# Two tile tables for the experts: seven full tiles first, the last routing beside them

### Which function is being tuned?

```python
x = x + tanh(g_xattn[0]) * L0_attention(layernorm(x), ctx)
x = x + tanh(g_ffn[0]) * L0_experts(layernorm(x))     # below
x = x + tanh(g_xattn[1]) * L1_attention(layernorm(x), ctx)
x = x + tanh(g_ffn[1]) * L1_mlp(layernorm(x))

# L0_experts
logits = x @ router_w.T
top_v, top_i = jax.lax.top_k(logits, 2)
rw = softmax(top_v)
combine = zeros((T, 8)).at[arange(T)[:, None], top_i].add(rw)
h = gelu(einsum('th,efh->etf', x, w1) + b1)
y = einsum('etf,ehf->eth', h, w2) + b2
out = einsum('eth,te->th', y, combine)
```

### Which lines change?

The two blocks are now in one function and share their buffers. The table is written in two parts. In the last attention group, a first table lists seven full tiles, from the counts of the groups ahead of it; the second block starts on those. The last group's routing, its scatter, the eight fills and the second table (16 tiles) run in the second block beside them, and the load of the eighth tile waits for them. The folding of the layer 1 weights goes to group 1 of attention, and the eight key folds and eight value folds go between positions 15 and 65 of the plan, in one bank, the key folds as one fp32 matmul instead of three fp32r ones. The plan has 40 jobs: 23 tiles in a row, then the MLP groups. Group 0 is gathered after 15 tiles, as are groups 1 to 3, then 17, 19, 21 and 23.

```diff
+EARLY = EXPERTS - 1
+LATE = TILES - EARLY
 def tiles_before(g):
-    return 2 * (g + 1) + EXPERTS - 1
+    return EARLY + max(EXPERTS, 2 * (g + 1))

 class Plan:
-    JOBS = ([("tile", j) for j in range(18)] + [("mlp", 0), ("tile", 18), ("tile", 19), ("mlp", 1), ("tile", 20), ("mlp", 2),
-            ("tile", 21), ("tile", 22), ("mlp", 3), ("mlp", 4), None, ("mlp", 5), None, ("mlp", 6), None, ("mlp", 7)])
-    FIRST_PREPARED, LORA = 2, {(4, 3): 0, (6, 3): 1}
+    MLP_AT = (24, 26, 28, 31, 33, 35, 36, 39)
+    JOBS = [("tile", j) for j in range(TILES)] + [None] * (MLP_AT[-1] + 1 - TILES)
+    for g, p in enumerate(MLP_AT):
+        JOBS[p] = ("mlp", g)
+    FIRST_PREPARED, LORA = 11, {(13, 1): 0, (17, 0): 1}
+    RANK, POS, TOTAL, OPENED, START, LIES, ROWS, TABLE = 0, 1, 5, 6, 9, 10, 13, 14
+    FOLDS = {s: i for i, s in enumerate([*range(15, 52, 3), 59, 62, 65])}
...
 # first block, last attention group, TensorE
+                        if last and s == EARLY_TOTAL:
+                            pe.wait_ge(ranks_read, GROUPS - 1)
+                            totals(GROUPS - 1)
+                        if last and s == EARLY_START:
+                            places(1, CLOSINGS)
+                        if last and s == EARLY_ROWS:
+                            rows(1, CLOSINGS, EARLY, 2)
...
-                tail()
...
 # second block, TensorE
+                    def fold(i):
+                        g = i % GROUPS
+                        if i == 0:
+                            pe.wait_ge(t_table, 2)
+                            pe.wait_ge(ctx_back, 32)
+                        elif i <= GROUPS:
+                            pe.wait_ge(t_key_out, i)
+                        else:
+                            pe.wait_ge(t_val_out, i - GROUPS)
...
+                        if i < GROUPS:
+                            nc.tensor.matmul(att_ps[:, 0:GB * CTX], fold1[:, :], flat(ctx_one[0:CDIM, g * GB:(g + 1) * GB, :]),
+                                             start=True, stop=True).then_inc(t_key, 1)
+                        else:
+                            for b in range(GB):
+                                mm = nc.tensor.matmul(att_ps[0:CTX, b * DIM:(b + 1) * DIM], ctx_one[:, g * GB + b, :], wv1[:, :],
+                                                      start=True, stop=True)
+                            mm.then_inc(t_val, 1)
+                    route_turn()
+                    route_logits()
                     turn("tile", 0, 0)
                     turn("tile", 1, 1)
...
+                        if s == PLAN.RANK:
+                            route_ranks()
+                        if s == PLAN.TOTAL:
+                            pe.wait_ge(ranks_read, GROUPS)
+                            totals(GROUPS)
+                        if s == PLAN.START:
+                            places(2, OPENINGS)
+                        if s == PLAN.ROWS:
+                            rows(2, OPENINGS, LATE, 3)
+                        if s in PLAN.FOLDS:
+                            fold(PLAN.FOLDS[s])
...
 # second block, the DMA queue, in the order of the jobs
                         if kind == "tile":
                             if n + BUFS < TILES:
+                                if n + BUFS == EARLY:
+                                    sp.wait_ge(t_table, 2)
                                 sp.wait_ge(y_out, n + 1)
                                 load_w(n + BUFS)
                             store(n)
                             if n + BUFS < TILES:
+                                if n + BUFS == EARLY:
+                                    sp.wait_ge(filled, 16 * (BLANK // TILE + EXPERTS))
+                                    sp.wait_ge(scattered[GROUPS - 1], 16 * SLOTS)
                                 load_x(n + BUFS)
+                            if n + BUFS == EARLY - 1:
+                                fill()
```

More of the change, by code:

```diff
@@ L1 @@
-from collections import namedtuple
 from contextlib import ExitStack
@@ L91, in flat, with tiles_before, __init__, clear_of @@
     return ap.rearrange("p a b -> p (a b)")
-Kept = namedtuple("Kept", "ident ones_r slot_of table gates keysT values xs_dram ys_dram w_dram")
-def head_attention(nc, d, x, keep):
+AHEAD = 3
+BUFS = 4
+def tiles_before(g):
+    return EARLY + max(EXPERTS, 2 * (g + 1))
+class Plan:
+    MLP_AT = (24, 26, 28, 31, 33, 35, 36, 39)
+    JOBS = [("tile", j) for j in range(TILES)] + [None] * (MLP_AT[-1] + 1 - TILES)
+    for g, p in enumerate(MLP_AT):
+        JOBS[p] = ("mlp", g)
+    AT = {job: p for p, job in enumerate(JOBS) if job}
+    POSITIONS = FCH * len(JOBS)
+    GATHER_EVERY, GATHERED = 9, 8
+    FIRST_PREPARED, LORA = 11, {(13, 1): 0, (17, 0): 1}
+    RANK, POS, TOTAL, OPENED, START, LIES, ROWS, TABLE = 0, 1, 5, 6, 9, 10, 13, 14
+    FOLDS = {s: i for i, s in enumerate([*range(15, 52, 3), 59, 62, 65])}
+    def __init__(self):
+        self.gather, self.stat, self.norm, self.turn, self.scores, self.prob, self.out, self.mlp_norm = ({} for _ in range(8))
+        for g in range(GROUPS):
+            stored = FCH * (self.AT["tile", tiles_before(g) - 1] + 1) + 4
+            self.gather[g] = max(stored, self.gather[g - 1] + self.GATHER_EVERY) if g else stored
+            self.stat[g] = self.gather[g] + self.GATHERED
+            self.norm[g] = self.stat[g] + 2
+            wide = int(g < 5)
+            self.turn[g] = self.clear_of(2, self.norm[g] + 1 + 2 * wide)
+            self.scores[g] = self.turn[g] + 1 + wide
+            self.prob[g] = self.scores[g] + 3 + wide
+            self.out[g] = self.clear_of(1, self.prob[g] + 1 + wide)
+            self.mlp_norm[g] = FCH * (self.AT["mlp", g] - 2) + (g == GROUPS - 1)
+    def clear_of(self, c, s):
+        return s + 1 if s % FCH == c else s
+    def job(self, p):
+        return self.JOBS[p] if 0 <= p < len(self.JOBS) and self.JOBS[p] else (None, None)
+    def chunk(self, s):
+        kind, n = self.job(s // FCH)
+        return kind, n, s % FCH
+    def earlier(self, p):
+        return next((self.JOBS[q] for q in range(p - 1, -1, -1) if self.JOBS[q] and (q - p) % 2 == 0), (None, None))
+    def turns(self, s):
+        kind, n = self.job(s // FCH + 2) if s % FCH == 2 else (None, None)
+        return [(kind, n)] * (kind is not None) + [("attention", g) for g in range(GROUPS) if self.turn[g] == s]
+    def groups(self, step, s):
+        return [g for g in range(GROUPS) if step[g] == s]
@@ L104, in head_attention, with high_from_dve, batches, network @@
+PLAN = Plan()
+def high_from_dve(c):
+    return c in (1, 2)
+def batches(g):
+    return slice(g * GB, (g + 1) * GB)
+def network(nc, d, x, out, keep):
+    def rows_of_x(n):
+        return d["x"].rearrange("b t d -> (b t d)")[0:n * XROW].rearrange("(r w) -> r w", w=XROW)
     with ExitStack() as ctx:
@@ L392, in _, with right @@
                     nc.vector.tensor_tensor(xn_lo[:, :], second[0][:, :], xn_hi[:, :], ALU.subtract)
+        def right(name, shape, dt=F32):
+            return keep.enter_context(nc.sbuf_tensor(name, shape, dt, side="right"))
+        routerT, wv1 = right("routerT", [DIM, EXPERTS]), right("wv1", [CDIM + 1, DIM])
+        key_bias, fold1 = right("key_bias", [P, 1]), right("fold1", [CDIM, DIM])
+        xr, xrT = [right(f"route_x{n}", [P, GB, XROW]) for n in range(2)], right("route_xT", [P, GTOK])
@@ new lines, in network @@
+        lead, lead_t = right("lead", [P, GB]), right("lead_tanh", [P, GB])
+        half_gate, minus_gate = right("half_gate", [P, 1]), right("minus_gate", [P, 1])
+        pos_u = right("pos_u", [P, SLOTS], U32)
+        region = right("region", [P, EXPERTS])
+        counted, fill_row = right("counted", [1, EXPERTS]), right("fill_row", [1, EXPERTS], U32)
+        rstats, rmv = right("route_stats", [P, GB, 6]), right("route_mean_var", [P, GB, 2])
+        rveps, rrstd, rshift = (right(n, [P, GB]) for n in ("route_var_eps", "route_rstd", "route_shift"))
@@ new lines, in network @@
+        best, best_at = right("best", [P, GB, 8]), right("best_at", [P, GB, 8], U32)
+        best_f = right("best_f", [P, 2, GB])
+        hot = right("hot", [P, SLOTS * EXPERTS])
+        chosen = right("chosen", [P, GB, EXPERTS], F32R)
+        before = right("chosen_before", [P, GB, EXPERTS], F32R)
+        ranked = right("ranked", [P, GB * EXPERTS])
+        placed = right("placed", [P, SLOTS, EXPERTS])
+        pos_f = right("pos_f", [P, SLOTS])
+        ones, above = right("ones", [P, P]), right("above", [P, P])
@@ new lines, in network @@
+        above_r = right("above_r", [P, P], F32R)
+        iota8 = right("iota8", [P, EXPERTS])
+        counts = right("counts", [P, GROUPS + 1, EXPERTS], F32R)
+        iota_tile = right("iota_tile", [GROUPS * EXPERTS, LATE])
+        expert_row, blank_row = right("expert_row", [1, GROUPS * EXPERTS]), right("blank_row", [1, LATE])
+        tiles_at = [right(f"tiles_at{i}", [GROUPS * EXPERTS, 4]) for i in range(3)]
```

(209 more changed lines are left out.)

1213 lines of the change are left out of this document (609 added, 604 removed).

### What does the profiler show before the change?

The page is one execution under the profiler, slowest core; times in us unless marked ns, Lnnn a source line. Parts: engine busy times, 40 slices in busy tenths (PEclk is TensorE's granted clock), DMA queues, the critical chain, the costliest instruction groups (busy, mean ns, idle before and its releaser), DMA issues. The chain is left out here.

```text
span 862.8 us, 13976 instructions
## 1 busy us (share of the span) xinstructions
PE 771.1 (89%) x4413; PEld 641.2 (74%) x4413; DVE 623.5 (72%) x1888; ACT 526.8 (61%) x952; POOL 405.2 (47%) x639
## 2 busy tenths in 40 slices
PE   4989999999999999999999997659998878897986
PEld 4769988878888888788788886548776656675754
DVE  3678988889889888888898884138786565757432
ACT  0756666766666666766666654447676656776451
POOL 0026345756656566557565563400004466664620
PEclk8979999999999999999999997869999899999998
DMA  7624014324324233243242013476777566421210
GB/s 185 182 49 125 29 43 126 95 57 142 82 65 142 71 112 104 72 126 85 68 140 74 4 65 82 123 273 211 233 222 239 149 181 173 119 53 36 62 37 26
DMA packets 47457, 96.27 MB, mean 112 GB/s; under 512 B 13828, under 2 KB 29767, under 8 KB 42471
## 3 DMA queue, kind: packets, MB, share of 16 engines
q1 hardware_dynamic: 39511, 86.88, 34.0%
q0 software_dynamic: 7680, 8.43, 4.4%
q10 hardware_dynamic: 192, 0.06, 0.0%
HBM read 73.51 MB, written 46.52 MB: 139 GB/s over the span
## 5 line engine op out<-in xcount | busy, mean ns | idle before, releaser
L1060 POOL TENSOR_TENSOR prob<-expd,inv 128x464 f32<-128x464 f32 (+1 forms) x256 | 144.8, 585 | 169.0 <-DVE inv L860 157.9
L607 PEld LDWEIGHTS acc<-vals,probT 120*128 120x128 f32 x1024 | 134.1, 191 | 7.5 <-issue 0.9
L607 PE MATMUL acc<-vals,probT 120*128 120x128 f32 x1024 | 135.2, 275 | 0.7 <-issue 0.7
L775 ACT ACTIVATE vals<-val_ps 116x512 f32<-116x512 f32 x128 | 76.4, 597 | 83.9 <-PE val_ps L555 83.8
L850 DVE TENSOR_TENSOR keys_lo<-key_ps,keys_hi 128x464 fp32r<-128x464 f32 x123 | 78.0, 634 | 39.2 <-ACT keys_hi L791 33.5
L797 ACT ACTIVATE expd<-shifted 128x480 f32<-128x480 f32 x128 | 77.0, 601 | 31.1 <-DVE shifted L870 31.1
L870 DVE TENSOR_TENSOR shifted<-score_ps,top 128x464 f32<-128x464 f32 (+1 forms) x256 | 92.5, 403 | 4.3
L562 PE MATMUL probT_ps<-ident,prob 128*120 128x128 f32 x512 | 79.9, 278 | 15.7 <-POOL prob L1060 14.4
L857 DVE TENSOR_REDUCE total<-expd 128x4 f32<-128x464 f32 (+1 forms) x256 | 89.8, 392 | 4.4 <-ACT expd L797 3.3
L866 DVE TENSOR_REDUCE top<-score_ps 128x4 f32<-128x464 f32 (+1 forms) x256 | 87.7, 384 | 7.1 <-PE score_ps L555 7.1
L770 ACT ACTIVATE probT<-probT_ps 120x512 f32<-120x512 f32 x128 | 76.3, 596 | 26.7 <-PE probT_ps L562 26.2
(11 more groups left out here) (334 smaller groups left out, 1759.0 us busy)
## 6 DMA issues: line engine op xcount, KB each, us to landing
w<-expert_rows SPq DMA_DIRECT2D x23, 1026.5 KB, 6.0
slot_outputs<-in_x SPq DMA_DIRECT2D x96, 211.0 KB
expert_rows<-expert_split SPq DMA_DIRECT2D x16, 512.0 KB, 3.7
xs<-slot_rows SPq DMA_DIRECT2D x23, 258.0 KB, 2.8
slot_outputs<-yo SPq DMA_DIRECT2D x23, 256.0 KB, 2.3
slot_rows<-in_x SPq DMA_DIRECT2D x15, 258.0 KB, 4.5
vals<-vipa_scratch SPq DMA_DIRECT2D x128, 8.0 KB
expert_in<-in_w1T SPq DMA_DIRECT2D x8, 256.0 KB, 2.8
```

Of the source, the lines that this page charges most:

```text
L607: mm = nc.tensor.matmul(acc[:, b * DIM:(b + 1) * DIM], probT[:, h * TOK:(h + 1) * TOK], vals[s % 2][:, h * DIM:(h + 1) * DIM], start=(s == ...
L775: nc.scalar.activation(vals[u % 2][0:ORG, :], val_ps[0:ORG, :], ACT.Copy).then_inc(vals_ready, 1)
L1060: op = nc.gpsimd.tensor_tensor(out, part, bcast(inv[:, u % 2, seg, :], n), ALU.mult)
```

### How fast was the old version?

| | |
|---|---|
| time, median of 3 (us) | 862.24 (859.75 to 862.31) |
| profiled execution (us), its span | 864.53, 862.8 |
| busy share of the span: PE, DVE, ACT, POOL | 89%, 72%, 61%, 47% |
| PE busy from 120 to 555 | 411.95 of 435.00 |
| PE busy from 555 to 575 | 5.58 of 20.00 |
| PE busy from 585 to 640 | all of it |
| PE busy from 640 to 863 | about 83% |
| issue of the eight fill transfers | 545.90, 9.69 us long |
| first load of the second block issued at | 562.36 |

### Did it help?

The kernel now needs 2.1% more time.

The changed kernel takes 881.35 us (878.83 to 884.07) against 862.27 us (859.75 to 863.03) measured beside it: ratio 1.0207, 95% interval 1.0173 to 1.024. The profiled execution has a span of 882.1 us against 862.8 us, so 19.3 us are to be found.

A forecast was written before the change was run, and what follows sets the result against it. Bound: waits between two phases, later GpSimd's row gathers. First gather 645 - 25 + 14 + 1 (ranks, table) + 4 + 2 + 39 = 680, perhaps 7 less; 673 + 153 + 49 = 875 us, 1.5% slower, range 858 to 888.

The forecast's parts named there:

- Third tile about 25 us earlier: Start of the tiles after attention: the third tile's turn comes some 25 us earlier, as first tiles need no last-group table.
- 2 us for steps within attention: Within attention on TensorE: the added steps delay the first gather by 2 us.
- 39 us for six more tiles ahead of the first gather: Before the first gather: it waits for fifteen tiles instead of nine, six more, adding 39 us.
- 14 us for 15 folds ahead of the first gather: Beside the tiles on TensorE: 15 folds ahead of the first gather at 0.95 us each, adding 14 us.
- 4 us for the eight fills: Load of the eighth tile: eight fill transfers, 9.7 us of issue, hold it back, adding 4 us.
- First gather at 673: GpSimd's first gather: the terms sum to a start at 680, perhaps 7 less, so 673 was taken.
- allowance of 7 for a late store: At the first gather: perhaps 7 us less, as the old start held a late store.
- 153 us for seven groups: GpSimd's chain of gather groups: three among tiles at 24 us and four at 20.3 make 153 us.
- 49 us for the end: From the last gather to the kernel's end: 49 to 52 us expected, 49 used in the sum.
- The strongest way to a faster kernel: Gather groups take 19.5 us each, the first starts at 667, the end shrinks by 3: 853 us; chance of faster 0.25.

### Why the prediction of a slower kernel was right, and which terms were off

The forecast was 875 us, slower, in a range of 858 to 888. Measured were 881.35 us against 862.27.

**The cause.** The change makes the first group's gather wait for 15 stored tiles instead of 9, and with it the layer 1 attention and MLP, whose groups the plan puts behind the tiles. The new plan alone, put into the kernel before, took 887.38 us against 862.29, 25.1 us more; the changed kernel with the old plan (the first gather after nine tiles, MLP groups among the last tiles) took 857.40 us instead of 881.35, 24.0 us less. The plan costs 24 to 25 us on either side, and the rest of the change gains 5 to 6. About half of that cost is the late gathers: with the gathers of the old plan and the MLP groups still behind the tiles the kernel took 869.84 us. The other half is the place of the MLP groups. In the trace the first gather starts at 679.72 instead of 645.17; GpSimd does 0.4 us of work in the 111 us ahead of it, where it was idle for 59 us before. Between 742 and 826 TensorE is busy for only 57.3 of 84 us, since its tiles are used up and gathers feed it one group in 19 to 24 us.

**Third tile about 25 us earlier.** It came 25.5 us earlier (554.66 against 580.19). Right, but the sum then adds 2 us for steps within attention. Attention did end 2.4 us later, and the 25.5 us are measured behind that, so the 2 us were counted once too often.

**39 us for six more tiles ahead of the first gather.** Right, and it is the largest term: with the old plan in the changed kernel the first gather came 38.3 us earlier (641.47), and with the new plan in the kernel before it came 37.3 us later (682.44).

**14 us for 15 folds ahead of the first gather.** Too high by about 2. The step took each fold at 0.95 us; beside the tiles a fold of the values holds the next matmul back by 0.79 us (one starts at 638.21 and the next matmul at 639.00), which makes 12 us for 15, by estimate. What the folds cost in the end is less. With 14 of 16 left out, 13 of them ahead of the first gather, that gather came 8.1 us earlier, and the time fell by 4.7 us by the medians, to 876.63. Two of the 13 saved nothing, as the wait for the eighth tile's rows behind them grew from 5.87 to 8.12 us.

**4 us for the eight fills.** Too low. TensorE waited 5.87 us for the rows of the eighth tile and 1.49 us for the second table, and the slower clock behind the wait for the rows cost about 1.6 us more: from that turn to the next TensorE takes 8.92 us for a tile (6.48) and a fold (0.8). The issues on the DMA queue show what delays the rows: eight fills, a load of weights, a store, and only then the tile's own load. The fills take 9.73 us to issue, and the load starts 4.2 us after the last of them, behind the kernel's wait for them to land. This is read from the queue; no run leaves the fills out.

```profile
579.46 9.73 SPq L1874 DMA_DIRECT2D slot_rows<-in_x  x8
590.02 0.36 SPq L1858 DMA_DIRECT2D w<-expert_rows  x1
591.17 0.36 SPq L1867 DMA_DIRECT2D slot_outputs<-yo  x1
593.43 0.35 SPq L1862 DMA_DIRECT2D xs<-slot_rows  x1
```

**First gather at 673, or 680 without an allowance of 7 for a late store.** It was at 679.72. The allowance was unfounded: with the new plan alone in the kernel before, third turn to first gather took 104.9 us (577.51 to 682.44), 39.9 more than the 65.0 before for six tiles of 6.48 us, so the old start held no late store to win back. That the sum without it fits so well is luck in part. From the third turn to the first gather the changed kernel takes 60.1 us more: 38.9 for six tiles, 7.4 for waits, about 1.6 for the slower clock, and 12.2 that are left for folds, ranks and table, less one LoRA product that now comes behind the first gather. Too much for the folds and the 2 us counted twice made up for too little for the waits.

**153 us for seven groups.** They took 146.3. The gaps were 21.8, 22.3, 20.5, 19.0, 19.2, 19.8 and 23.7 us. With few tiles left three groups are faster than the fastest before (20.3). The strongest way to a faster kernel that the prediction named had this right in kind, but it needed 19.5 us for all seven and a first gather at 667.

**49 us for the end.** It took 56.1, the largest miss of a term. The end of the kernel before is 51.8 us; the sum took 49 without a reason, and did not look at which MLP groups the new plan puts beside the last attention. That the plan makes the end longer is shown: 56.9 us with the new plan in the kernel before, 49.3 with the old plan in the changed kernel. The chain of waits that ended last in the changed kernel, around the scores of the last group (L1546), its values (L1558) and its addition on VectorE (L1778):

```profile
844.93 1.58 PE hid_ps L1434 x2
...
848.51 2.01 PE y_ps L1460 x8
850.52 1.54 PE hid_ps L1434 x2
852.06 0.88 PE att_ps L1546 x8
852.94 0.90 PE y_ps L1460 x8
853.84 0.86 PE hid_ps L1434 x2
854.70 0.89 PE y_ps L1460 x8
...
858.20 0.44 PE att_ps L1552 x4
858.64 0.42 PE y_ps L1456
...
859.30 1.09 PE y_ps L1460 x8
860.39 0.86 PE hid_ps L1434 x2
861.25 0.91 PE out_ps L1558 x8
...
862.25 1.14 DVE x_sb L1778 x4
```

Two MLP groups stand side by side there, and their matmuls (L1434, L1460) take turns with the last attention's. From the last group's root on GpSimd (843.55) to that addition are 18.7 us; before the change, from 828.22 to 841.53, they were 13.3. That is 5.4 us, and the end grew by 4.3. In this stretch of the chain stand 12 matmuls of the first kind and 40 of the second, before the change 8 and 8; at the 0.43 and 0.11 us that each takes at full clock the difference is about 5.3 us.

**The whole.** The forecast of 875 us is 6 us from the measured 881.35, and closer than its terms deserve: the first gather came 6.7 us later than the 673 of the sum, the seven groups were 6.7 us shorter, and these two cancelled by luck. What is left is the 7.1 us of the end.

**What the sum left out.** The place of the gathers and the place of the MLP groups are not one term. With the gathers early and the MLP groups still behind the tiles the kernel took 869.84 us: the last gather started at 790.02, 36 us earlier than in the changed kernel, and yet 80.7 us followed, as TensorE was still at work on the MLP. The forecast treated the gather chain as the only limit. In the changed kernel that held for most of the way from the third group's gathers to about 826; behind that the chain that ended last runs through TensorE's attention and MLP matmuls of the last groups.

### What carries over to other kernels?

When work is started earlier, ask what consumes it: here some 25 us won at the start of a stage became 3.7 us at its first consumer with the old plan (24.2 us at the third tile), and a loss with the new one. A stage that feeds a serial chain on a slow engine should reach that chain's first input soon, and filler for the fast engine should be kept to lie beside the chain; two plans crossed with two starts (four kernels) part the two terms, and a fifth kernel with the gathers moved alone parts the plan's own cost. A guard written for any input (15 tiles) can cost more than the overlap that it allows: with these inputs nine were enough, and the old counts gave back 11.5 us with the jobs left in place (869.84 us), 24.0 with the old jobs too. With another distribution of tokens over the experts such a kernel could gather rows that are not yet stored.

### What did the runs show of the hardware?

TensorE's granted clock fell where the gathers spread its work. In the changed kernel it is 1.00 while TensorE is busy without a gap (640 to 680), 0.84 from 742 to 802 and 0.78 from 802 to 826, where it is busy for 68% and 69% of the time: a mixture of its two levels, 1.2 and 2.4 GHz. Before the change the stretch of the gathers, 84% busy, had 0.98. The Trainium skill (TensorE: Matmul & The Clock Gate, What's actually happening) says that the clock gate is set by how busy the array has been recently; the traces agree with it. What the lower clock costs in the stretch of the gathers is not shown, as TensorE mostly waits there.

Elsewhere its price can be read. After the wait of 5.87 us for the eighth tile's rows TensorE has a granted clock of 0.50, its lower level, from 599.04 to 602.49; six matmuls of 512 columns take 2.71 us (599.78 to 602.49), and the next six, at the upper level, 1.43 us (602.49 to 603.92):

```profile
601.21 0.63 PE L1427 MATMUL hid_ps<-xT_hi,w 128*128 128x512 f32 x1
...
603.23 0.40 PE L1427 MATMUL hid_ps<-xT_hi,w 128*128 128x512 f32 x1
```

With the old plan in the changed kernel the slower stretch behind the same wait was longer, 9.0 us at 0.51. It also stands in the chain at the end: from 844 to 852 the granted clock is 0.57, two pairs of hid_ps matmuls take 1.58 and 1.54 us and eight y_ps matmuls 2.01 us, where a pair takes 0.86 and eight take 0.90 us from 852 on. That is 2.5 us of the chain that ended last. So in this kernel a wait that empties TensorE costs more than its own length.
